# A late block's low part made in one VectorE pass instead of two, and one TensorE wait for it per block instead of two

## The chip, the cores and the metric

One Trainium2 chip, one core. The metric is the device time of the program in microseconds, from runs of the whole kernel; lower is better. One further execution was recorded by the hardware profiler, and all rows below are of that one.

## What is computed

`x` is 8192 x 128 and `adj` is 8192 x 8192, all fp32. Two layers, each followed by a layer norm over the 128 features:

```
msg     = x @ W0 + B0
weights = where(adj < 1, exp(-(1/adj - 1)**2 / (2 * 0.5**2)), 0)
x1      = layernorm(x + weights @ msg)

h       = proj(mobius_add(proj(mobius_matvec(W1, x1)), hyp_bias))
tan     = logmap0(h)
y       = adj @ tan
z       = expmap0(relu(logmap0(proj(expmap0(y)))))
out     = layernorm(x1 + proj(z))
```

The two products with an 8192 x 8192 matrix, `weights @ msg` and `adj @ tan`, are nearly all of the work. The second can only use rows of `tan` that the first has finished.

## The kernel before, in words

**Tiling.** `adj` is cut into 16 x 16 blocks. A block (i, b) is 512 rows by 512 columns, 1 MB, and lies in SBUF as a tile of 128 partitions x 2048 values (`T` = 4 slices of 128 x 512). Row i of blocks gives 512 rows of the result, kept turned in one PSUM bank of 128 x 512.

**First stage** (some 1475 us). All 256 blocks go through layer 0: SyncE loads the block, ScalarE takes a logarithm and two exponentials, VectorE two passes, TensorE multiplies. On the way, blocks of the second product whose columns of `tan` exist already are done as well ("early" blocks); their sums are put into DRAM (`part_dram`).

**Late stage** (the rest). 127 blocks of the second product are left. They are listed in `LATE` in the order of work, and this text calls them m = 0 to 126. They belong to 16 rows, taken in the order `ROWS`; this text calls them row 0 to row 15 by their place in that order. Two kinds of late block:

- fp32 blocks: m = 0 to 6 (all of row 0), and one late block of each of the 13 later rows that have six or more of them (`WHOLE = (5,)` is an index, counted from 0, into the row's list), such as m = 60, 68 and 75. TensorE multiplies the loaded tile as it is, 4 matmuls that appear as 8 in the trace (L1015).
- split blocks, 107 of them (`SPLIT`; j is a block's place in it). The tile is split into a high part that TensorE takes as fp32r and a low part, the remainder. ScalarE writes the high part (L514, a copy with rounding to `pair_hi`), VectorE the low part (L805, `pair - pair_hi` to `pair_lo`), and TensorE does three matmuls for each of the four slices (L1005 high x high, L1006 with `pair_lo`, L1007 with the low part of `tan`), 12 in all.

**Halves.** ScalarE and VectorE work on half tiles, 128 x 1024 (`HALVES`). `hi_ready` counts ScalarE's halves, `lo_ready` VectorE's. TensorE waits for a half of `lo_ready` before slice 0 and for the other before slice 2. Three buffers of each part (`NS` = 3): ScalarE writes half 0 of block j + 3 when TensorE has done half 0 of block j (`half_done`), and half 1 when TensorE has done all of block j. The loads of late blocks go round 7 buffers (`NA`) and wait for TensorE's end of the block seven before.

**Landings.** When a row's sums are complete, they "land": VectorE adds the early sums (L825, `o_t`; it waits for `row_done` of TensorE), TensorE turns the tile (L1022), ScalarE takes relu and two squares (L532 to L535), VectorE reduces (L829, L831), and then small operations go to and fro between VectorE (L834 to L851) and ScalarE (L538 to L545); VectorE adds x1 (L858, which also waits until the store of the row before, `out_y`, has left the tile `row`), takes the statistics (L864, L867) and the last scale (L871 to L877), and ScalarE writes the result (L554), which GpSimd stores (L415).

**Order in the late stage.** Each engine follows a table written out by hand in slots, two per block: slot 2m is the first half of block m, slot 2m + 1 the second. In a slot an engine does its half of the block and then the landing steps that are due. For row r the steps of VectorE are due at `LAND_FROM[r] + LAND_VECTOR[k]`, those of ScalarE at `LAND_FROM[r] + LAND_SCALAR[k]`. An instruction on an engine does not pass one ahead of it, so a landing step that waits holds up the next low part, and the other way round.

```
LAND_VECTOR = (4, 9, 10, 12, 14, 16, 16, 17, 22, 22)
LAND_SCALAR = (9, 13, 14, 21, 27)
...
LAND_FROM = [12, 34, 48, 62, 80, 94, 108, 124, 138, 158, 172, 186, 200, 218, 232, 252]
...
for slot in range(SLOTS + 1):
    if slot // 2 in SPLIT:
        split(slot // 2, slot % 2)
    for r, stage in due(slot, LAND_VECTOR):
        land(r, stage)
```

(The line `LAND_FROM` above shows the list's values; the program works it out from the row ends.)

Of the kernel before, what the change touches and what calls it, by code (L numbers as in the profile page):

```python
# [9 lines left out]
NB = N // BLK  # L10
T = BLK // P
NA = 7
# [100 lines left out]
def flushed(acc, n):  # L113

    return max([f + 1 for f, (at, a, _, _) in enumerate(FLUSHES) if a == acc and at <= n], default=0)


def late_row(r):
    return [b for q, b in LATE if q == r]
# [5 lines left out]
NS = 3  # L125
HALVES = (slice(0, T // 2), slice(T // 2, T))
# [25 lines left out]
def gnn_kernel(nc, x_cols, adj, w0, b0, w1, w1_cols, b1, eye, center, x1_dram, part_dram, out):  # L152
    f32 = mybir.dt.float32
    ALU = mybir.AluOpType
# [6 lines left out]
    with ExitStack() as ctx:  # L161
        f32r = mybir.dt.float32r

        def sb(name, shape, dtype=f32, stack=ctx):
            return stack.enter_context(nc.sbuf_tensor(name, shape, dtype))
# [4 lines left out]
        def sem(name):  # L170
            return ctx.enter_context(nc.semaphore(name))
# [4 lines left out]
        pair = [sb(f"pair{i}", [P, T, BLK]) for i in range(NA)]  # L176
# [26 lines left out]
        pair_hi = [sb(f"pair_hi{i}", [P, T, BLK], f32r) for i in range(NS)]  # L203
        pair_lo = [sb(f"pair_lo{i}", [P, T, BLK], f32r) for i in range(NS)]
# [39 lines left out]
        hi_ready = sem("hi_ready")  # L244
        lo_ready = sem("lo_ready")
# [49 lines left out]
        def late_count(m):  # L295

            r = LATE[m][0]
            if m + 1 == len(LATE) or LATE[m + 1][0] != r:
                return row_done, r + 1
            return late_done, m + 1 - r  # L300
# [5 lines left out]
        def late_loaded(m):  # L306

            return ((NB * NB + m) // NA + 1) * 16
# [258 lines left out]
        def _(dve):  # L567
            v = nc.vector
# [232 lines left out]
            def split(m, u):  # L801

                j = SPLIT.index(m)
                dve.wait_ge(hi_ready, 2 * j + u + 1)
                v.tensor_tensor(pair_lo[j % NS][:, HALVES[u], :], pair[(NB * NB + m) % NA][:, HALVES[u], :],  # L805
                                pair_hi[j % NS][:, HALVES[u], :].bitcast(f32), ALU.subtract).then_inc(lo_ready, 1)

            def last_lift():
                for k in range(2 * NB):
# [72 lines left out]
# [5 lines that stand above are left out]
# [3 lines left out]
        def _(pe):  # L890
# [99 lines left out]
            def late_layer1(m):  # L990
                r, b = LATE[m]
                row = late_row(r)
                acc = acc1[r % 2][:, :]
                if r < 2 and b == row[0]:
                    pe.wait_ge(part_ready, flushed(("acc1", r % 2), NB * NB + NB))
                if m in SPLIT:
                    j = SPLIT.index(m)
                    pe.wait_ge(tan_lo_ready, b + 1)
                    for t in range(T):
                        if t % (T // 2) == 0:  # L1000
                            pe.wait_ge(lo_ready, 2 * j + t // (T // 2) + 1)
                        hi, lo = tan_hi[:, b, t, :], tan_lo[:, b, t, :]
                        pair_h, pair_l = pair_hi[j % NS][:, t, :], pair_lo[j % NS][:, t, :]

                        mm(acc, hi, pair_h, start=(b == row[0] and t == 0), stop=False)  # L1005
                        mm(acc, hi, pair_l, start=False, stop=False)  # L1006
                        last = mm(acc, lo, pair_h, start=False, stop=(b == row[-1] and t == T - 1))  # L1007
                        if t == T // 2 - 1:
                            last.then_inc(half_done, 1)
                else:  # L1010
                    pe.wait_ge(adj_loaded[(NB * NB + m) % NA], late_loaded(m))
                    if r == 0:
                        pe.wait_ge(tan_ready, b + 1)
                    for t in range(T):
                        last = mm(acc, tan[:, b, t, :], pair[(NB * NB + m) % NA][:, t, :],  # L1015
                                  start=(b == row[0] and t == 0), stop=(b == row[-1] and t == T - 1))
                last.then_inc(late_count(m)[0], 1)
# [7 lines left out]
            for m, (r, b) in enumerate(LATE):  # L1025
                late_layer1(m)
                if m == 0:
                    lift(NB - 1)
                if 2 * m - LAND_TENSOR in LAND_FROM:
                    land(LAND_FROM.index(2 * m - LAND_TENSOR))  # L1030
# [33 lines left out]
```

## Time and profile before

| | |
|---|---|
| time, median of 3 runs | 1837.26 us (1832.62 to 1838.73) |
| the profiled execution: time | 1836.57 us |
| its span | 1834.7 us |
| mean granted TensorE clock | 0.991 of full speed |
| TensorE / VectorE / ScalarE busy, whole span | 95% / 92% / 93% |
| late stage, from the first split block to the last | 1475.0 to 1820.0 us |

The profile's own time is 1.9 us more than its span, and 0.7 us under the median of the runs. A row of the timeline gives the start, the duration, the engine, the line, what is written and read, and in brackets how long the engine had been idle and what ended that. Several equal instructions in a row are merged: "5.76 ... x5" is five that take 5.76 us from the start of the first to the end of the last. On VectorE an instruction can start before the one ahead has ended, so that spacing and duration differ. TensorE's weight loads are listed as PEld; the first load of a block (L1005) stands behind the block's wait and marks where TensorE begins it.

### The profile page before, as it was taken

To read this page: it belongs to the slowest core of one execution; us is meant where nothing else is said; L and a number is where in the kernel's file an instruction comes from. 1 tells how busy PE (TensorE), PEld (TensorE's weight loads), DVE (VectorE), ACT (ScalarE), POOL (GpSimd) and SP (SyncE) were. 2 spreads that over 40 slices of the span, in tenths; PEclk is the share of its full clock that TensorE was granted. 3 is DMA by queue.
4 is the path that set the end of the run, shared out by engine and by line. 5 is a ranking of instruction groups with operands and counts; after the bars stand their busy time and mean duration, and the time that the engine had idled before them with its cause. 6 is when DMAs were issued, how large, how long until landed. Compare 5 with 4: busy or idle time off the path is not lost.

```text
span 1834.7 us, 14897 instructions
## 1 busy us (share of the span) xinstructions
PE 1751.4 (95%) x4913; PEld 899.9 (49%) x4913; DVE 1697.1 (92%) x2178; ACT 1705.2 (93%) x1467; POOL 75.9 (4%) x126
## 2 busy tenths in 40 slices
PE   6877999999999999999999999999999999999996
PEld 3432434443444444444444444444444477777775
DVE  7999999999999999999999999999999699999997
ACT  8999999999999999999999999999999488878885
POOL 0000000100000000000000000000000000000000
PEclk8998999999999999999999999999999999999998
DMA  8556877987887877777776676767666699999994
GB/s 336 185 183 221 324 294 304 298 305 262 296 309 285 295 291 280 276 278 273 271 253 254 243 249 255 252 234 258 234 235 212 239 373 394 407 396 409 393 412 162
DMA packets 80253, 524.42 MB, mean 286 GB/s; under 512 B 9584, under 2 KB 10480, under 8 KB 20400
## 3 DMA queue, kind: packets, MB, share of 16 engines
q1 hardware_dynamic: 68688, 491.48, 70.4%
q0 software_dynamic: 11488, 31.99, 6.1%
q8 instruction: 39, 0.64, 0.1%
q14 instruction: 38, 0.31, 0.0%
HBM read 503.78 MB, written 19.66 MB: 285 GB/s over the span
## 4 chain that ended last, share of the span: by engine, by line
PE 56%; ACT 21%; DVE 16%; issue 5%; DMA 3%; SPq 0%; ACTq 0%
PE acc L923 23%; ACT wt L440 9%; PE acc L963 8%; ACT wt L446 7%; DVE wt L639 6%; DVE wt L633 6%; PE acc L1005 5%; PE acc L1006 5%; PE acc L1007 5%; PE acc L950 5%; ACT wt L434 4%; PE acc L1015 3%; DMA pair<-in_adj 3%; PE mx_ps L933 1%; PE turned L1022 0%
## 5 line engine op out<-in xcount | busy, mean ns | idle before, releaser
L923 PE MATMUL acc<-wt,msg 128*128 128x512 f32 x2048 | 924.1, 600 | 56.7 <-DVE wt L639 56.7
L633 DVE SCALAR_TENSOR_TENSOR wt<-pair,wt 128x2048 f32<-128x2048 f32 x256 | 585.4, 2287 | 81.9 <-ACT wt L440 81.1
L923 PEld LDWEIGHTS acc<-wt,msg 128*128 128x128 f32 x2048 | 386.3, 191 | 557.5 <-issue 475.5
L639 DVE SCALAR_TENSOR_TENSOR wt<-pair,wt 128x2048 f32<-128x2048 f32 x256 | 584.2, 2282 | 0.0
L434 ACT ACTIVATE wt<-pair 128x2048 f32<-128x2048 f32 x256 | 485.3, 1896 | 12.7 <-DMA pair<-in_adj 12.5
L446 ACT ACTIVATE wt<-wt 128x2048 f32<-128x2048 f32 x256 | 485.0, 1894 | 2.7 <-DVE wt L633 2.7
L440 ACT ACTIVATE wt<-wt 128x2048 f32<-128x2048 f32 x256 | 485.0, 1894 | 0.0
L963 PE MATMUL acc<-other,tan 128*128 128x512 f32 x648 | 291.3, 592 | 0.0
L514 ACT ACTIVATE pair_hi<-pair 128x1024 fp32r<-128x1024 f32 x214 | 218.8, 1054 | 45.0 <-PE acc L1007 40.9
L805 DVE TENSOR_TENSOR pair_lo<-pair,pair_hi 128x1024 fp32r<-128x1024 f32 x214 | 251.4, 1214 | 1.4 <-ACT pair_hi L514 1.1
L963 PEld LDWEIGHTS acc<-other,tan 128*128 128x128 f32 x648 | 122.8, 190 | 153.1 <-issue 153.1
L1005 PE MATMUL acc<-pair_hi,tan_hi 128*128 128x512 f32 x428 | 173.3, 405 | 0.0
L950 PE MATMUL acc<-pair,tan 128*128 128x512 f32 x384 | 172.6, 592 | 0.0
L1007 PE MATMUL acc<-pair_hi,tan_lo 128*128 128x512 f32 x428 | 166.8, 390 | 0.0
L1006 PE MATMUL acc<-pair_lo,tan_hi 128*128 128x512 f32 x428 | 166.6, 389 | 0.0
L950 PEld LDWEIGHTS acc<-pair,tan 128*128 128x128 f32 x384 | 72.9, 190 | 91.4 <-issue 91.4
L1005 PEld LDWEIGHTS acc<-pair_hi,tan_hi 128*128 128x128 f32 x428 | 80.4, 188 | 19.6 <-issue 3.8
L1006 PEld LDWEIGHTS acc<-pair_lo,tan_hi 128*128 128x128 f32 x428 | 80.4, 188 | 18.8 <-issue 3.1
L1007 PEld LDWEIGHTS acc<-pair_hi,tan_lo 128*128 128x128 f32 x428 | 80.3, 188 | 17.0
L1015 PE MATMUL acc<-pair,tan 128*128 128x512 f32 x160 | 71.3, 592 | 0.9 <-DVE tan L749 0.9
L382 POOL DMA_DIRECT2D early_sums<-part x43 | 32.4, 754 | 851.2 <-DVE part L762 794.9
L1015 PEld LDWEIGHTS acc<-pair,tan 128*128 128x128 f32 x160 | 30.1, 189 | 33.9 <-issue 32.9
(144 smaller groups left out, 663.1 us busy)
## 6 DMA issues: line engine op xcount, KB each, us to landing
pair<-in_adj SPq DMA_DIRECT2D x383, 1024.0 KB, 5.6
other<-in_adj SPq DMA_DIRECT2D x81, 1024.0 KB, 7.2
early_sums<-part POOLq DMA_DIRECT2D x43, 256.0 KB, 6.4
x_in<-in_x_cols POOLq DMA_DIRECT2D x16, 256.0 KB, 4.3
x_rows<-row POOLq DMA_DIRECT2D x16, 256.0 KB, 5.5
x_in<-x_rows POOLq DMA_DIRECT2D x16, 256.0 KB, 6.4
part<-early_sums POOLq DMA_DIRECT2D x16, 256.0 KB, 8.0
out_y<-row POOLq DMA_DIRECT2D x15, 256.0 KB, 6.6
```

The costliest lines, as they stand in the source:

```text
L434: nc.scalar.activation(wt[n % NX][:, :, :], pair[n % NA][:, :, :], ACT.Ln, bias=TINY_R).then_inc(ln_ready, 1)
L440: nc.scalar.activation(wt[n % NX][:, :, :], wt[n % NX][:, :, :], ACT.Exp, scale=-2.0).then_inc(inv_ready, 1)
L446: nc.scalar.activation(wt[n % NX][:, :, :], wt[n % NX][:, :, :], ACT.Exp, bias=-2.0, scale=4.0).then_inc(e_ready, 1)
L633: v.scalar_tensor_tensor(buf, pair[n % NA][:, :, :], 0.5, buf, ALU.subtract, ALU.mult).then_inc(z_ready, 1)
L639: v.scalar_tensor_tensor(buf, pair[n % NA][:, :, :], 1.0, buf, ALU.is_lt, ALU.mult).then_inc(w_ready, 1)
L805: v.tensor_tensor(pair_lo[j % NS][:, HALVES[u], :], pair[(NB * NB + m) % NA][:, HALVES[u], :], pair_hi[j % NS][:, HALVES[u], :].bitcast(f3 ...
L923: last = mm(acc0[odd][:, :], msg[:, b, t, :], wt[(i * NB + b) % NX][:, t, :], start=(b == 0 and t == 0), stop=(b == NB - 1 and t == T - 1))
L950: mm(acc1[i % 2][:, :], tan[:, b, t, :], pair[(i * NB + b) % NA][:, t, :], start=(b == OWN[i][0] and t == 0), stop=(b == OWN[i][-1] and t ...
L963: last = mm(sums[:, :], tan[:, c, t, :], other[j % NO][:, t, :], start=(n == taken[0][0] and t == 0), stop=(n == taken[-1][0] and t == T - 1))
L1005: mm(acc, hi, pair_h, start=(b == row[0] and t == 0), stop=False)
L1006: mm(acc, hi, pair_l, start=False, stop=False)
L1007: last = mm(acc, lo, pair_h, start=False, stop=(b == row[-1] and t == T - 1))
```

## The change

VectorE makes the low part of a late block in one instruction over the whole tile (128 x 2048), in the second slot of the block, behind both of ScalarE's halves. `lo_ready` counts blocks. TensorE waits for it once, before slice 0. ScalarE still works in halves; buffers, loads, the table of landings and the fp32 blocks (still index 5 of a row's list) are as before.

```diff
             def split(m, u):

                 j = SPLIT.index(m)
-                dve.wait_ge(hi_ready, 2 * j + u + 1)
-                v.tensor_tensor(pair_lo[j % NS][:, HALVES[u], :], pair[(NB * NB + m) % NA][:, HALVES[u], :],
-                                pair_hi[j % NS][:, HALVES[u], :].bitcast(f32), ALU.subtract).then_inc(lo_ready, 1)
+                if u == 1:
+                    dve.wait_ge(hi_ready, 2 * j + 2)
+                    v.tensor_tensor(pair_lo[j % NS][:, :, :], pair[(NB * NB + m) % NA][:, :, :],
+                                    pair_hi[j % NS][:, :, :].bitcast(f32), ALU.subtract).then_inc(lo_ready, 1)
...
                 if m in SPLIT:
                     j = SPLIT.index(m)
                     pe.wait_ge(tan_lo_ready, b + 1)
+                    pe.wait_ge(lo_ready, j + 1)
                     for t in range(T):
-                        if t % (T // 2) == 0:
-                            pe.wait_ge(lo_ready, 2 * j + t // (T // 2) + 1)
```

The landing steps keep their slots, so the pass over a block now stands behind those that lay between its halves. On VectorE around m = 62 to 64, where the landing of row 6 adds x1 and that of row 7 begins, the order before is (m = 62 reads pair3, m = 63 pair4, m = 64 pair5):

```order
L805 TENSOR_TENSOR pair_lo1<-pair3,pair_hi1 128x1024
L849 TENSOR_TENSOR s<-s 128x4
L850 TENSOR_SCALAR s<-s 128x4
L851 TENSOR_TENSOR s<-s 128x4
L858 SCALAR_TENSOR_TENSOR row<-x1_t,s,x_in 128x128 x4
L805 TENSOR_TENSOR pair_lo1<-pair3,pair_hi1 128x1024
L864 BN_STATS stats<-row 128x6 x4
L867 BN_AGGR moments<-stats 128x2 x4
L805 TENSOR_TENSOR pair_lo2<-pair4,pair_hi2 128x1024 x2
L805 TENSOR_TENSOR pair_lo0<-pair5,pair_hi0 128x1024
L825 TENSOR_TENSOR o_t<-acc1_1,part 128x512
L805 TENSOR_TENSOR pair_lo0<-pair5,pair_hi0 128x1024
```

and in the changed kernel (its lines behind the edit are one higher):

```order
L850 TENSOR_TENSOR s<-s 128x4
L851 TENSOR_SCALAR s<-s 128x4
L852 TENSOR_TENSOR s<-s 128x4
L859 SCALAR_TENSOR_TENSOR row<-x1_t,s,x_in 128x128 x4
L806 TENSOR_TENSOR pair_lo1<-pair3,pair_hi1 128x2048
L865 BN_STATS stats<-row 128x6 x4
L868 BN_AGGR moments<-stats 128x2 x4
L806 TENSOR_TENSOR pair_lo2<-pair4,pair_hi2 128x2048
L826 TENSOR_TENSOR o_t<-acc1_1,part 128x512
L806 TENSOR_TENSOR pair_lo0<-pair5,pair_hi0 128x2048
```

L858 (now L859), with its wait for the store of the row before, had half of block 62 ahead of it and has none now; L825 (now L826), with its wait for TensorE, had half of block 64 ahead of it and has none now.

At the start of the late stage, VectorE's order before, behind the last `tan_lo` (blocks 7, 8, 9, 10, ... read pair4, pair5, pair6, pair0):

```order
L805 TENSOR_TENSOR pair_lo0<-pair4,pair_hi0 128x1024 x2
L805 TENSOR_TENSOR pair_lo1<-pair5,pair_hi1 128x1024
L825 TENSOR_TENSOR o_t<-acc1_0,part 128x512
L805 TENSOR_TENSOR pair_lo1<-pair5,pair_hi1 128x1024
L805 TENSOR_TENSOR pair_lo2<-pair6,pair_hi2 128x1024 x2
```

In the changed kernel block 7 is one instruction there, which needs both of ScalarE's halves, then comes L826, and then blocks 8 and 9 whole.

## Rows read from the trace of the kernel before

**Rows 1.** Windows: the late stage; engines' busy us, granted clock, DMA share, GB/s.
```profile
1474.00:1820.00 346.00, 345.97 (x1454) 267.10 (x1452) 333.46 (x666) 275.45 (x439) 23.72 (x44) 1.00 0.96 383
```

**Rows 2.** Waits in the late stage, 1474 to 1820: total us, times, longest.
```profile
ACT pair_hi L514 <- PE acc L1007: 40.9, 77, 2.9
...
PEld acc L1005 <- issue: 3.8, 14, 0.7
...
DVE row L858 <- DMA out_y<-row: 2.0, 4, 0.7
DVE pair_lo L805 <- ACT pair_hi L514: 1.1, 6, 0.3
PEld turned L1022 <- DVE o_t L825: 0.9, 3, 0.4
```

**Rows 3.** The page's costliest groups: xcount | busy us, mean ns | idle before.
```profile
L633 DVE SCALAR_TENSOR_TENSOR wt<-pair,wt 128x2048 f32<-128x2048 f32 x256 | 585.4, 2287 | 81.9 <-ACT wt L440 81.1
...
L514 ACT ACTIVATE pair_hi<-pair 128x1024 fp32r<-128x1024 f32 x214 | 218.8, 1054 | 45.0 <-PE acc L1007 40.9
L805 DVE TENSOR_TENSOR pair_lo<-pair,pair_hi 128x1024 fp32r<-128x1024 f32 x214 | 251.4, 1214 | 1.4 <-ACT pair_hi L514 1.1
```

**Rows 4.** Timeline, the start of the late stage: ScalarE, VectorE, TensorE's weight loads.
```profile
1473.27 7.68 ACT L514 ACTIVATE pair_hi<-pair 128x1024 fp32r<-128x1024 f32 x8
...
1475.03 3.48 DVE L805 TENSOR_TENSOR pair_lo<-pair,pair_hi 128x1024 fp32r<-128x1024 f32 x3
...
1476.36 0.19 PEld L1005 LDWEIGHTS acc<-pair_hi,tan_hi 128*128 128x128 f32 x1 [0.67 <-issue]
```

**Rows 5.** Timeline of VectorE: landing of row 6 and start of row 7's, blocks 61 to 64.
```profile
1627.27 2.33 DVE L805 TENSOR_TENSOR pair_lo<-pair,pair_hi 128x1024 fp32r<-128x1024 f32 x2
...
1630.79 1.14 DVE L858 SCALAR_TENSOR_TENSOR row<-x_t,s,x_in 128x128 f32<-128x128 f32 x4 [0.72 <-DMA out_y<-row]
1631.85 1.22 DVE L805 TENSOR_TENSOR pair_lo<-pair,pair_hi 128x1024 fp32r<-128x1024 f32 x1
...
1634.18 3.46 DVE L805 TENSOR_TENSOR pair_lo<-pair,pair_hi 128x1024 fp32r<-128x1024 f32 x3
1637.56 0.68 DVE L825 TENSOR_TENSOR o_t<-acc,part 128x512 f32<-128x512 f32 x1
1638.16 2.35 DVE L805 TENSOR_TENSOR pair_lo<-pair,pair_hi 128x1024 fp32r<-128x1024 f32 x2
```

**Rows 6.** Timeline of TensorE's weight loads: where blocks 62, 63 and 64 begin.
```profile
1633.71 0.19 PEld L1005 LDWEIGHTS acc<-pair_hi,tan_hi 128*128 128x128 f32 x1
...
1636.43 0.19 PEld L1005 LDWEIGHTS acc<-pair_hi,tan_hi 128*128 128x128 f32 x1
...
1639.70 0.19 PEld L1005 LDWEIGHTS acc<-pair_hi,tan_hi 128*128 128x128 f32 x1
```

**Rows 7.** Timeline of VectorE: landing of row 9's start, blocks 81 to 83; later blocks 87, 88.
```profile
1685.51 0.69 DVE L825 TENSOR_TENSOR o_t<-acc,part 128x512 f32<-128x512 f32 x1
1686.12 5.76 DVE L805 TENSOR_TENSOR pair_lo<-pair,pair_hi 128x1024 fp32r<-128x1024 f32 x5
...
1703.46 1.22 DVE L805 TENSOR_TENSOR pair_lo<-pair,pair_hi 128x1024 fp32r<-128x1024 f32 x1
...
1707.51 2.35 DVE L805 TENSOR_TENSOR pair_lo<-pair,pair_hi 128x1024 fp32r<-128x1024 f32 x2
```

**Rows 8.** Timeline of TensorE's weight loads: where blocks 81, 87 and 88 begin.
```profile
1688.36 0.19 PEld L1005 LDWEIGHTS acc<-pair_hi,tan_hi 128*128 128x128 f32 x1
...
1704.60 0.19 PEld L1005 LDWEIGHTS acc<-pair_hi,tan_hi 128*128 128x128 f32 x1
...
1708.03 0.19 PEld L1005 LDWEIGHTS acc<-pair_hi,tan_hi 128*128 128x128 f32 x1
```

**Rows 9.** Timeline of VectorE: block 53's first half and the landing step behind it.
```profile
1602.14 1.22 DVE L805 TENSOR_TENSOR pair_lo<-pair,pair_hi 128x1024 fp32r<-128x1024 f32 x1
1603.65 0.17 DVE L838 TENSOR_SCALAR s<-s 128x4 f32<-128x4 f32 x1 [0.28 <-ACT s L542]
```

## The prediction

> **What bounds the kernel now.** I read the windows first. The edit touches only the late stage, and there TensorE is busy for the whole 346 us at a granted clock of 1.00, while VectorE is busy for 333.5 of them [rows 1]. The reader is to see two engines close together: VectorE has 12.5 us to spare over 107 split blocks and 16 landings. The table of waits comes next: TensorE waited for its operands 3.8 + 0.9 us in all, and ScalarE, which is not the bound, 40.9 us for TensorE [rows 2]. So the late stage goes at TensorE's pace, and nothing that makes VectorE cheaper can give more than those 4.7 us. The question is whether the low part still comes in time. For that I laid the timeline of VectorE beside the points where TensorE begins a block. A block begins every 2.72 us (1636.43 less 1633.71 [rows 6]), an fp32 block gives VectorE a rest, and just ahead of it, or behind a landing, the second half is ready only after TensorE has begun the block: block 63 begins at 1636.43 [rows 6] and its second half ends at 1634.18 + 1.13 + 1.22 = 1636.5 [rows 5]; block 88 begins at 1708.03 [rows 8] and its second half ends at 1707.51 + 1.22 = 1708.7 [rows 7]. The second half may be late by up to 1.36 us, half a block, today. After the change it may not be late at all.
>
> **What is removed.** 214 passes over 128x1024 become 107 over 128x2048. A half takes 1.214 us [rows 3], and 512 values take 0.68 [rows 5], so another 1024 cost 1.06: 2.28 for the whole. The nearest row of that size, L633, has 2.287 us [rows 3]. Bounds: 2.28, and twice a half, 2.43. I take 2.28, since a row of the same size and type stands there. But halves overlap in the trace: five of them take 5.76 us [rows 7], that is one each (5.76 - 1.22) / 4 = 1.135 us. VectorE is therefore occupied for 2.27 us by two halves and for about 2.20 by a whole pass (the same overlap of 0.08), and saves 0.07 us a block, 7.5 us in all. All of it lies beside TensorE's work.
> The Trainium skill (VectorE: DVE Perf Modes, the section on the TRN2 errata) says that each instruction pays SBUF's latency once, so that few large tiles beat many small ones, and gives (N + 151) / 0.96 ns, which makes two halves 2.45 us and one pass 2.29. By that rule the saving would be 0.16 us a block, 16.8 in all, and an estimate by it would put the time some 6 us under mine, since four to seven passes lie ahead of each stall below. The row of five passes, 1.135 apart, speaks for 0.07.
> TensorE loses 107 of its 214 waits. Its spacing of 2.72 us per block has the second wait inside it and 12 equal steps, so I put that at nothing; the most it could give is the 4.7 us above.
>
> **What is added: lateness.** The whole pass needs both of ScalarE's halves, stands behind the landing steps that lay between the halves, and TensorE needs all of it at slice 0. From the end of a pass to TensorE's first load I take 0.1 us (1475.03 + 1.22 = 1476.25 to 1476.36 [rows 4]). Three kinds of place lose time.
>
> *The start.* TensorE already waits 0.67 us for block 7's first half [rows 4]. ScalarE's second half ends at 1473.27 + 0.95 + 1.05 = 1475.3 (its eight passes take 7.68 us, so they are 0.95 apart [rows 4]). The whole pass runs from there to 1477.6, and TensorE begins at 1477.7 in place of 1476.36: **1.3 us**.
>
> *A landing step that waits for others.* Before, VectorE had half a block to do ahead of it; now it sits idle there, and does 1.1 us more behind it. The landing of row 6: L858 begins at 1630.79, released by the store of row 5 after a wait of 0.72 [rows 5]. It can't begin sooner. The pass over block 62 runs from 1631.85 to 1634.1 (before: half of it, to 1633.07), TensorE begins at 1634.2 where it began at 1633.71 [rows 6], 0.5 later. Block 63 is ready 1.07 - 0.07 = 1.0 later than before, 1637.5, and TensorE begins at 1637.6, 1.2 later. Block 64 is ready at 1639.38 + 0.93 = 1640.3, in time for 1639.70 + 1.2. The landing costs **1.2 us**.
> The landing of row 9: L825 begins at 1685.51 [rows 7], when TensorE has finished row 8. The pass over block 81 then runs to 1688.4, 1.07 later than its second half ended. VectorE is without a gap from there to block 88, and each pass gives back 0.07: block 87 is ready at 1704.68 + 1.07 - 0.42 = 1705.3 for a start at 1704.60 [rows 7, 8], 0.8 late with the 0.1; block 88 at 1708.72 + 1.07 - 0.49 = 1709.3 for 1708.03, **1.4 us** late.
> Some landings wait for ScalarE as well: L838 behind block 53's first half was released at 1603.65 [rows 9]; without that half ahead of it VectorE waits from 1602.14 on, 1.5 us.
>
> *The same working at the other landings*, from their timelines, with the store's landing as the earliest start of L858: rows 1 to 14 lose 1.4, 1.6, 0.5, 0, 1.1, 1.2, 0.9, 0 (the little that row 8 loses is in row 9's), 1.4, 0.9, 1.4, 1.1, 0.1 and 0.4, together 12.0. A loss isn't carried on: VectorE rests by up to 1.2 us at the next L825, and a TensorE that is late only moves the others with it. Nor is it made good, since TensorE has no slack. Row 15 lands as before.
>
> **Sum.** 1836.6 + 1.3 + 12.0 = 1849.9 us for the profiled execution; the median of the runs shown is 0.7 above it. I give 1850. Costed at nothing: ScalarE (hidden in its 40.9 us of waiting for its buffers; if that were gone, 1.06 us per half would count), and the loads, 7 buffers deep, which wait for TensorE and move with it.
>
> **Rivals.** About 0.3% (5.5 us) is what a measurement of this kernel can tell from no change.
> 1. *The lateness is absorbed.* VectorE would run further ahead behind each fp32 block and the savings would cover the landings. For it: block 81's second half ends at 1686.12 + 1.22 = 1687.3, 1.0 ahead of TensorE's 1688.36 [rows 7, 8]. Against it: the waits on the store and on the row's end pin VectorE in time, whatever it saves. Then only the start is left: 1838. Chance 0.14.
> 2. *Faster.* If VectorE were what TensorE follows, 7.5 us would come off, 1829; TensorE waited only 4.7 us, so at most 1832. Chance 0.02, with anything else that is faster.
> 3. *VectorE becomes the bound of whole rows.* Should a landing wait three times, for the store, the row's end and ScalarE (1.1 + 0.5 + 1.4 = 3.0 us), fourteen cost 42 us; VectorE has 12.5 spare and 7.5 saved, so 22 us are missing and TensorE follows: 1836.6 + 1.3 + 22 = 1860. It decides as soon as the idle time of VectorE in the late stage is gone. A pass of 2.43 us works the same way, as it costs 0.08 more a block instead of giving back 0.07. Chance 0.16.
> 4. *The edit does not reach the trace*, because VectorE waits for ScalarE's second half anyway: no, it waited for ScalarE only 1.1 us in all [rows 2].
>
> **How the numbers follow.** The forecast, 1850, has 0.68. Its own uncertainty: every landing's loss is a difference of two nearly equal times, known to some 0.3 us, and passes may cost 0.15 more than taken. The low end is the start and a quarter of the landings' sum, 1841; the high end is the third rival, 1860. Under 1841 lie the first two rivals. Faster by over 0.3%: 0.02. Within 0.3% (up to 1842.8): 0.14 for the first rival and 0.02 from the forecast's low edge, 0.16. Slower: 0.82.
>
> **What would show it.** L806 with 107 instructions of about 2.28 us. Waits of TensorE's L1005 in the late stage at 10 us or more where 3.8 stand now, most of them behind VectorE's L806, at blocks 7, 63 and 88 among others, and hardly any in the seven blocks behind an fp32 block. VectorE idle ahead of L859 and L826. The late stage longer by 13 us, the first stage unchanged, granted clock still 1.00. I am wrong if TensorE shows no new wait (rival 1), if VectorE has less idle time than before and TensorE waits at nearly every block (rival 3), or if the time went into the first stage.

## The result and the profile after

The changed kernel takes 1847.88 us (median of 4 runs, 1845.38 to 1848.77) against 1835.27 us for the kernel before (median of 4 runs, 1832.62 to 1838.73): ratio 1.0066, 95% interval 1.0054 to 1.0078. It is slower by some 12.6 us. The prediction added 13.3 us (1.3 and 12.0) to the profiled execution; its rounded 1850 lies 14.7 above the median of before given here, 1835.27, and 2.1 above the measured time. The changed kernel's profiled execution took 1848.77 us with a span of 1847.0.

The windows of the late stage in the changed kernel, to be laid beside [rows 1]:

```profile
1474.00:1832.00 358.00, 351.03 (x1454) 266.30 (x1452) 329.20 (x559) 276.98 (x438) 23.67 (x44) 1.00 0.94 369
```

TensorE has as many matmuls as before, but is busy for 351.0 of 358.0 us where it was busy for all of 346. VectorE has 4.3 us less work and 28.8 us of idle time where it had 12.5. The granted clock is 1.00 in both. The stretch is 12 us longer, but only 7 of them stand as idle time of TensorE: the ends of matmuls are modelled in this profile, and the rest stands as busy. What TensorE lost is therefore read from the starts of its blocks, below. The table of waits of the changed kernel, 1474 to 1835 (total us, times, longest), beside [rows 2]:

```profile
ACT pair_hi L514 <- PE acc L1007: 53.0, 93, 3.1
...
PEld acc L1005 <- issue: 17.5, 35, 2.0
...
DVE o_t L826 <- PE acc L1007: 8.5, 7, 2.9
...
PE acc L1005 <- DVE pair_lo L806: 6.8, 14, 1.2
...
DVE s L839 <- ACT s L542: 4.5, 5, 1.3
DVE pair_lo L806 <- ACT pair_hi L514: 4.2, 9, 0.5
...
DVE row L859 <- DMA out_y<-row: 3.8, 4, 1.2
```

TensorE's loads at a block's start (L1005) waited 3.8 us and now wait 17.5; its matmuls there wait 6.8 for the low part, which is partly the same time. Of the waits at L1005, 13 of 0.24 us each stand behind an fp32 block in both kernels, with the low part ready long before (by 1.4 us or more in the kernel before); they are not waits for VectorE. Without them it is 0.7 us before and 14.4 now. VectorE in its turn waits longer for the row's end (L826), ScalarE (L839, L806) and the store (L859).

The page's groups of the changed kernel, beside [rows 3]:

```profile
L806 DVE TENSOR_TENSOR pair_lo<-pair,pair_hi 128x2048 fp32r<-128x2048 f32 x107 | 242.2, 2282 | 4.5 <-ACT pair_hi L514 4.2
```

The whole pass takes 2.282 us, as taken (2.28). Two of them behind each other, in the timeline below, take 4.48, so they are 2.20 apart: 0.07 less than two halves.

**Where the time went.** I cut the run at TensorE's first load of block 7 and its last load of block 126. Before, these are at 1476.36 [rows 4] and here:

```profile
1819.36 0.19 PEld L1007 LDWEIGHTS acc<-pair_hi,tan_lo 128*128 128x128 f32 x1
```

so this stretch takes 343.00 us. In the changed kernel:

```profile
1477.37 0.19 PEld L1005 LDWEIGHTS acc<-pair_hi,tan_hi 128*128 128x128 f32 x1 [2.01 <-issue]
...
1831.59 0.19 PEld L1007 LDWEIGHTS acc<-pair_hi,tan_lo 128*128 128x128 f32 x1
```

that is 354.22, 11.2 more. The load of block 7 had waited 0.67 us [rows 4] and now waits 2.01, 1.3 more. The first stage came out 0.3 shorter in this execution (block 7 begins 1.0 later, not 1.3). 11.2 + 1.3 - 0.3 = 12.2, and the spans differ by 12.3. So all of it is in the two places that the sum named, the start and the landings.

The place where the landing of row 9 begins and where its blocks 87 and 88 come, in the changed kernel (VectorE, then TensorE's loads), beside [rows 7, 8]:

```profile
1692.97 0.69 DVE L826 TENSOR_TENSOR o_t<-acc,part 128x512 f32<-128x512 f32 x1 [1.17 <-PE acc L1007]
1693.58 2.28 DVE L806 TENSOR_TENSOR pair_lo<-pair,pair_hi 128x2048 fp32r<-128x2048 f32 x1
...
1710.64 2.28 DVE L806 TENSOR_TENSOR pair_lo<-pair,pair_hi 128x2048 fp32r<-128x2048 f32 x1
...
1714.61 4.48 DVE L806 TENSOR_TENSOR pair_lo<-pair,pair_hi 128x2048 fp32r<-128x2048 f32 x2
```

```profile
1695.97 0.19 PEld L1005 LDWEIGHTS acc<-pair_hi,tan_hi 128*128 128x128 f32 x1
...
1713.04 0.19 PEld L1005 LDWEIGHTS acc<-pair_hi,tan_hi 128*128 128x128 f32 x1 [0.88 <-issue]
...
1717.01 0.19 PEld L1005 LDWEIGHTS acc<-pair_hi,tan_hi 128*128 128x128 f32 x1 [0.74 <-issue]
```

VectorE stands idle for 1.17 us ahead of L826, where it had a half pass to do. The pass over block 81 ends at 1695.86, 0.11 before TensorE's load. That over block 87 ends at 1712.92 and TensorE begins at 1713.04; that over block 88 (the first of the two) at 1716.89 and TensorE begins at 1717.01. In all three TensorE follows 0.11 to 0.12 us behind VectorE: it waited. Block 81 began 7.61 later than before, block 87 8.44, block 88 8.98, and block 80, ahead of them, 7.46.

### The profile page after: what moved, and what is told of

Same layout as the page of the kernel before. It is cut to its first block, busy times and chain, and to the rows that moved or that the text cites. A ratio compares the mean times of both kernels' runs of the same rounds, so it can differ in the third digit from the quotient of the medians.

```text
span 1847.0 us, 14790 instructions
## 1 busy us (share of the span) xinstructions
PE 1757.3 (95%) x4913; PEld 899.1 (49%) x4913; DVE 1693.7 (92%) x2071; ACT 1706.7 (92%) x1467; POOL 75.7 (4%) x126
## 4 chain that ended last, share of the span: by engine, by line
PE 48%; DVE 21%; ACT 21%; issue 5%; DMA 4%; SPq 0%; ACTq 0%; DVEq 0%
PE acc L924 23%; ACT wt L440 9%; PE acc L964 8%; ACT wt L446 7%; DVE wt L639 6%; PE acc L951 6%; DVE wt L633 5%; DVE pair_lo L806 4%; ACT wt L434 4%; DMA pair<-in_adj 3%; PE acc L1005 3%; PE acc L1007 3%; PE acc L1006 3%; PE acc L1015 2%; DMA out_y<-row 2%
## 5 line engine op out<-in xcount | busy, mean ns | idle before, releaser
L434 ACT ACTIVATE wt<-pair 128x2048 f32<-128x2048 f32 x256 | 485.3, 1896 | 13.0 <-DMA pair<-in_adj 12.9
L806 DVE TENSOR_TENSOR pair_lo<-pair,pair_hi 128x2048 fp32r<-128x2048 f32 x107 | 242.2, 2282 | 4.5 <-ACT pair_hi L514 4.2
L1005 PE MATMUL acc<-pair_hi,tan_hi 128*128 128x512 f32 x428 | 174.4, 407 | 7.0 <-DVE pair_lo L806 6.8
L1005 PEld LDWEIGHTS acc<-pair_hi,tan_hi 128*128 128x128 f32 x428 | 80.3, 188 | 33.5 <-issue 17.5
```

Of the source, the lines that this page charges most:

```text
L434: nc.scalar.activation(wt[n % NX][:, :, :], pair[n % NA][:, :, :], ACT.Ln, bias=TINY_R).then_inc(ln_ready, 1)
L806: v.tensor_tensor(pair_lo[j % NS][:, :, :], pair[(NB * NB + m) % NA][:, :, :], pair_hi[j % NS][:, :, :].bitcast(f32), ALU.subtract).then_i ...
```

## The experiments

All were compared with the kernel before, run on the same chip as the experiment. "Over before" is the difference of the medians, from 4 to 12 runs of each changed kernel. "Stretch" is the time from TensorE's first load of block 7 to its last load of block 126 in the profiled execution, and "start" the wait recorded at block 7 beyond the 0.67 of before; both come from the timeline as above. They leave out the first stage, whose length differs by several us between executions.

| kernel | over before, us | ratio, 95% interval | start | stretch less 343.0 |
|---|---|---|---|---|
| the change | 12.6 | 1.0054 to 1.0078 | 1.3 | 11.2 |
| e1_one_wait | 4.2 | 1.0010 to 1.0029 | 1.1 | 2.9 |
| e2_second_slot | 4.7 | 1.0016 to 1.0034 | 0 | 4.6 |
| e7_halves_one_wait | 13.9 | 1.0060 to 1.0084 | 1.1 | 14.6 |
| e3_first_slot | 25.3 | 1.0119 to 1.0147 | 1.3 | 22.7 |
| e6_turn_later | 42.6 | 1.0214 to 1.0241 | 1.3 | 40.8 |
| e5_store_step_later | 10.7 | 1.0043 to 1.0066 | 1.3 | 10.0 |
| e9_second_row_tile | 9.4 | 1.0033 to 1.0058 | 1.3 | 8.1 |
| e4_low_last | 1.3 | 0.9997 to 1.0014 | -0.4 | 1.0 |
| e8_three_more_split | 3.3 | 1.0012 to 1.0029 | -0.4 | 4.2 |
| e10_whole_30 | 0.3 | 0.9993 to 1.0012 | 0 | 1.4 |

### One wait, halves kept (e1_one_wait)

```diff
-                    for t in range(T):
-                        if t % (T // 2) == 0:
-                            pe.wait_ge(lo_ready, 2 * j + t // (T // 2) + 1)
+                    pe.wait_ge(lo_ready, 2 * j + 2)
+                    for t in range(T):
```

> VectorE's two halves stay where they were; only TensorE's wait is moved: one wait per block, for both halves. If the losses come from the whole block being asked for at slice 0, TensorE loses what the second halves were behind its block starts in the trace before (1.02 at block 7, 0.69 at 26, 1.02 at 36, 0.38 at 67, 0.34 at 74, 0.69 at 88, 0.68 at 105, plus 0.1 each), 4 to 6.5 us more than before, about half of the change's loss. If the losses come from how VectorE's pass is placed behind landing steps that wait, this one stays within 1.5 us of before.

Measured 4.2 us, the low edge of the expectation. In its timeline block 7 begins later (a wait of 1.81 in place of 0.67), and blocks 26, 36, 88 and 105 lose 0.6, 0.4, 0.6 and 0.7, blocks 25, 59 and 87 another 0.2, 0.4 and 0.2; block 67 loses nothing and 74 nothing. As I read it, TensorE's earlier losses give VectorE's second halves room later on, so that they don't all add up.

### Halves in the second slot (e2_second_slot)

```diff
-                dve.wait_ge(hi_ready, 2 * j + u + 1)
-                v.tensor_tensor(pair_lo[j % NS][:, HALVES[u], :], pair[(NB * NB + m) % NA][:, HALVES[u], :],
-                                pair_hi[j % NS][:, HALVES[u], :].bitcast(f32), ALU.subtract).then_inc(lo_ready, 1)
+                for half in (0, 1) if u == 1 else ():
+                    dve.wait_ge(hi_ready, 2 * j + half + 1)
+                    v.tensor_tensor(pair_lo[j % NS][:, HALVES[half], :], pair[(NB * NB + m) % NA][:, HALVES[half], :],
+                                    pair_hi[j % NS][:, HALVES[half], :].bitcast(f32),
+                                    ALU.subtract).then_inc(lo_ready, 1)
```

> Two halves as before, TensorE waits by half as before, but both halves stand in the block's second slot, behind the landing steps, as the whole pass does in the change. If placement alone made the loss: 10 to 13 us over before, with waits at the same blocks as in the change. If placement and the whole-block wait are needed together (my theory: the first half is then 1.1 us earlier than the whole, and the second is wanted 1.36 us later): 0 to 3 us over before. The start costs nothing here: block 7's first half can run as before.

4.7 us, above what I expected (0 to 3) and far under the 10 that placement alone would cost. Placement has a price of its own even where TensorE may begin on half a low part.

### Both, without the longer pass (e7_halves_one_wait)

The edit is that of e2_second_slot and that of e1_one_wait together; against the change, only the pass is cut in two.

> The change with the pass cut in two again and nothing else: both halves in the second slot, TensorE waits once, for both. Against the change it has 107 passes of VectorE more. At 0.07 us a block, with four to seven blocks ahead of each late one, 3 to 6 us slower than the change: 15 to 18 over before. By the Trainium skill's rule (VectorE: DVE Perf Modes, the section on the TRN2 errata) 0.16 us a block, 7 to 11 slower. If the two parts, place and one wait, don't add up beyond what each cost alone (4.2 and 4.7 us), it is 9 over before.

13.9 us over before, 1.3 over the change, with intervals that overlap; in the profiled executions start and stretch together are 15.7 against the change's 12.6, 3.1 more. The expectation by 0.07 us a block was 15 to 18 over before, and it was too high. What the one longer pass is worth is not settled by this: the medians can't be told apart, and the single pair of profiled executions says 3 us. The two parts don't add up: 4.2 and 4.7 apart, 13.9 together. My reading is that a first half that may be used early covers the lateness of placement, and halves placed early cover a wait for the whole; without both covers TensorE sees all of it.

### The whole pass ahead of the landing steps (e3_first_slot), and TensorE's turning a block later (e6_turn_later)

```diff
-                if u == 1:
+                if u == 0:
                     dve.wait_ge(hi_ready, 2 * j + 2)
```

> The change, with the whole pass in the block's first slot, ahead of the landing steps that it now stands behind. By my theory L859's wait for the store and L826's wait for TensorE get a pass ahead of them again and cost nothing; left are the start (1.0) and the places where the second half was late without a landing step between the halves (36, 67, 74, 105: 0.3 to 0.9 each): 2 to 4 us over before. If the size of the pass or the one wait is the cause whatever the order, it stays at 9 to 12 over before. If VectorE waits for ScalarE's second half instead, its idle time ahead of L806 grows from 4.2 us to over 15.

25.3 us over before: my theory as it stood falls here. I had counted what VectorE does late for TensorE's matmuls, and not what it does late for TensorE's turning of a landed row. Waits of this kernel, 1474 to 1865:

```profile
DVE pair_lo L806 <- ACT pair_hi L514: 24.9, 24, 1.5
...
PEld turned L1022 <- DVE o_t L826: 18.8, 12, 2.9
...
PEld acc L1005 <- issue: 12.7, 26, 2.0
```

and the landing of row 8, VectorE and then TensorE's loads:

```profile
1665.11 2.26 DVE L806 TENSOR_TENSOR pair_lo<-pair,pair_hi 128x2048 fp32r<-128x2048 f32 x1
1667.28 0.68 DVE L826 TENSOR_TENSOR o_t<-acc,part 128x512 f32<-128x512 f32 x1
```

```profile
1668.02 0.42 PEld L1022 LDWEIGHTS turned<-eye_sb,o_t 128*128 128x128 f32 x4 [1.86 <-DVE o_t L826]
```

`o_t` now stands behind a whole pass, and TensorE, whose instructions don't pass each other either, waits for it and holds up its next block. So the slot that the change leaves L826 in, ahead of the pass, costs idle time, and the other costs more.

That is not all of it. Laid beside the kernel before, 15.2 of the 22.7 us arise at the blocks that stand directly behind a turning (2.9 at block 88 and 2.3 at block 26, for instance), and 7.5 at others, 1.3 each at blocks 40, 63, 78, 89 and 109. The third outcome of the expectation came as well: VectorE's idle time ahead of L806 is 24.9 us where the change has 4.2, since in the first slot the pass needs ScalarE's second half a slot sooner. Such a wait stands two blocks ahead of blocks 40, 63, 78 and 109. This is the pass over block 61:

```profile
1633.22 2.29 DVE L806 TENSOR_TENSOR pair_lo<-pair,pair_hi 128x2048 fp32r<-128x2048 f32 x1 [1.43 <-ACT pair_hi L514]
```

How much of the 15.2 us at the turnings also comes from these waits stays open. The next kernel moved TensorE's turning away from it:

```diff
-LAND_TENSOR = 2
+LAND_TENSOR = 4
```

> The whole pass in the block's first slot (that kernel lost 25 us), with TensorE's turning of a landed row one block later. There TensorE waited up to 2.9 us at L1022 for VectorE's L826, which had got a whole pass ahead of it, at nearly each landing, 1.3 to 1.7 us a time. If that is where those 25 us are, 16 to 20 of them go: 5 to 9 us over before. If VectorE's 25 us of waiting for ScalarE's second half are the cause, it stays at 20 or more over before.

42.6 over before. By the number that is the second outcome ("20 or more"), but the loss did not stay, it rose by 17. The wait at L1022 did go (1.2 us, once, is left), but ScalarE needs the turned tile next:

```profile
ACT x_t L532 <- PE turned L1022: 50.6, 16, 7.0
PEld acc L1005 <- issue: 45.9, 45, 2.4
```

While it waits it makes no high parts, and VectorE's wait for them at L806 rose to 32.1 us; that TensorE lacks those blocks later is my reading of the two. This run moved a wait and did not take one away, so it doesn't tell how much of the 25 us came from L1022; that rests on the block starts of e3_first_slot alone.

### The store's wait: its step later (e5_store_step_later), its cause removed (e9_second_row_tile)

```diff
-LAND_VECTOR = (4, 9, 10, 12, 14, 16, 16, 17, 22, 22)
+LAND_VECTOR = (4, 9, 10, 12, 14, 17, 17, 17, 22, 22)
```

> The change, with VectorE's steps 5 and 6 of a landing (L850 to L859, the one that waits for the store) one slot later, behind the block's whole pass and not ahead of it. My theory: the pass of that block comes 1.1 us or more earlier, the wait for the store (3.8 us in all) has a pass ahead of it again, and the losses of the landings of rows 2, 5, 9, 11 and 14 shrink by 0.6 to 1 each: 7 to 9 us over before where the change has 12.5. If the store's wait and its place don't matter: 12 to 13 over before.

10.7, between the two outcomes; the stretch is 1.2 us shorter than the change's and not 3 to 5. The store's wait is gone from the table of waits, but L806's waits for ScalarE rose from 4.2 to 7.0, and the losses moved by a block: blocks 25 and 87, which lose 0.8 each in the change, lose nothing, and blocks 26 and 88 behind them lose 1.5 each where they lost 0.6. Three landing steps (L850 to L868) now stand together ahead of those passes. So this run doesn't tell what the store's wait costs by itself. The other kernel takes the cause away: rows land in two tiles by turns (the second is a piece of `part` that is free by then), and a store has a whole row more to leave:

```diff
+        spare = part[:, NSTAGE - 1, :].rearrange("p (t f) -> p t f", t=T)
+
+        def out_row(i):
+
+            return row[:, :, :] if i % 2 == 0 else spare
...
-                    if i > 0:
-                        dve.wait_ge(out_stored, i * 16)
+                    if i > 1:
+                        dve.wait_ge(out_stored[i % 2], i // 2 * 16)
```

> The change with a second tile for a landed row, so that VectorE's L859 no longer waits for the store of the row before. In the change that wait is 3.8 us in four landings (rows 2, 5, 11 and 14). My theory: each of the four gives back most of its wait, 0.6 to 1.2 us, so that from TensorE's first split block to its last matmul it takes 2.5 to 3.8 us less than the change's 354.2, and the time is 8 to 10 us over before. If VectorE only meets the next wait instead (the row's end, or ScalarE), it is 12 over before and the stretch within 1 us of the change's.

9.4 over before, 3.2 under the change with intervals that just overlap, and a stretch of 351.08 against 354.22, 3.1 less: as expected.

```profile
1476.69 0.19 PEld L1012 LDWEIGHTS acc<-pair_hi,tan_hi 128*128 128x128 f32 x1 [2.01 <-issue]
...
1827.77 0.19 PEld L1014 LDWEIGHTS acc<-pair_hi,tan_lo 128*128 128x128 f32 x1
```

The block starts say where. In the change, the four landings with a wait for the store (rows 2, 5, 11 and 14; 0.75, 1.21, 0.66 and 1.16 us on VectorE) lose 0.7, 0.9, 0.6 and 0.9 us more than here, and the other rows lose the same in both to 0.1. So some 3 of the change's 11.2 us in the landings are the store's wait, which reaches TensorE almost in full.

### The low part wanted later (e4_low_last)

```diff
-                    pe.wait_ge(lo_ready, j + 1)
-                    for t in range(T):
-                        hi, lo = tan_hi[:, b, t, :], tan_lo[:, b, t, :]
-                        pair_h, pair_l = pair_hi[j % NS][:, t, :], pair_lo[j % NS][:, t, :]
-
-                        mm(acc, hi, pair_h, start=(b == row[0] and t == 0), stop=False)
-                        mm(acc, hi, pair_l, start=False, stop=False)
-                        last = mm(acc, lo, pair_h, start=False, stop=(b == row[-1] and t == T - 1))
-                        if t == T // 2 - 1:
-                            last.then_inc(half_done, 1)
+                    for t in range(T):
+                        if t % (T // 2) == 0:
+                            pe.wait_ge(hi_ready, 2 * j + t // (T // 2) + 1)
+                        pair_h = pair_hi[j % NS][:, t, :]
+                        mm(acc, tan_hi[:, b, t, :], pair_h, start=(b == row[0] and t == 0), stop=False)
+                        mm(acc, tan_lo[:, b, t, :], pair_h, start=False, stop=False)
+                    pe.wait_ge(lo_ready, j + 1)
+                    for t in range(T):
+                        last = mm(acc, tan_hi[:, b, t, :], pair_lo[j % NS][:, t, :], start=False,
+                                  stop=(b == row[-1] and t == T - 1))
+                        if t == 0:
+                            last.then_inc(half_done, 1)
```

> The change, with TensorE's 12 matmuls of a block in another order: the eight that read the high part first, behind waits on ScalarE's halves, then the wait for the low part and the four that read it. The low part is wanted 8 x 0.227 = 1.8 us later; the largest wait for it in the change was 0.9 beyond its time, so all of them go: within 1 us of before, or up to 1.5 under it, since the wait of 0.67 at block 7 goes too. If it stays over 5 us above before, the loss has another source than the low part's lateness (the 107 fewer waits, loads, the longer pass).

1.3 us over before, a ratio that can't be told from 1 (0.9997 to 1.0014), a little outside the 1 us expected.

```profile
1475.87 0.19 PEld L1004 LDWEIGHTS acc<-pair_hi,tan_hi 128*128 128x128 f32 x1 [0.24 <-issue]
```

VectorE's whole passes, their places and the single wait for the low part are all those of the change. The moment at which TensorE wants the low part moved by 1.8 us, and 11 of the 12.6 us are gone. (Two more things moved: TensorE waits for ScalarE's halves itself, and ScalarE's first buffer comes free after nine matmuls and not after six; neither gives TensorE anything earlier.) The order was not tried on the kernel before by itself. There it could end the 0.67 us at block 7 and hardly more, by the waits above. So the low part's lateness makes the loss, all but the last 1.3 us, which can't be told from nothing.

### Can the saved VectorE time be used? (e10_whole_30, e8_three_more_split)

e10_whole_30 makes the whole pass where no landing step lies between the halves and the block isn't among the late ones, 30 blocks in all, and keeps halves elsewhere:

```diff
+STEPS_BETWEEN = {at + n for at in LAND_FROM for n in LAND_VECTOR} | {2 * m for m in (7, 26, 36, 67, 74, 88, 89, 105)}
...
+                whole = 2 * m not in STEPS_BETWEEN
+                if whole and u == 0:
+                    return
+                if whole:
+                    dve.wait_ge(hi_ready, 2 * j + 2)
+                    v.tensor_tensor(pair_lo[j % NS][:, :, :], pair[(NB * NB + m) % NA][:, :, :],
+                                    pair_hi[j % NS][:, :, :].bitcast(f32), ALU.subtract).then_inc(lo_ready, 2)
+                    return
```

> The whole pass in only 30 of the 107 blocks, those that have no landing step between their halves and aren't among the late ones; all others as before. Their whole pass is ready before TensorE begins the block by the trace of before, save perhaps a few next to a late one. VectorE saves 30 x 0.07 = 2.1 us. If VectorE's time were worth anything: 1 to 2 us under before. By my theory TensorE has no wait left to give: 1 us under to 1.5 us over before.

0.3 over before, interval 0.9993 to 1.0012: worth nothing, as expected. In the profiled execution the stretch is even 1.4 us longer, 0.6 of it at block 88. e8_three_more_split is e4_low_last with the `LAND_VECTOR` of e5_store_step_later and three fp32 blocks split as well:

```diff
-SPLIT = [m for m, (r, b) in enumerate(LATE) if r > 0 and late_row(r).index(b) not in WHOLE]
+SPLIT = [m for m, (r, b) in enumerate(LATE) if r > 0 and (r in (1, 9, 15) or late_row(r).index(b) not in WHOLE)]
```

> An attempt at a version better than both: TensorE's low-part matmuls last, the store's step one slot later, and the fp32 block of rows 1, 9 and 15 split too, since a split block takes TensorE 2.72 us and an fp32 block 3.43. If VectorE has room for three more passes of 2.2 us, 3 x 0.7 = 2 us under before at best. If VectorE has no room there, each costs up to 2.9 us of its lead, and the time is 0 to 4 us over before.

3.3 over before. TensorE waits for the low part again:

```profile
PEld acc L1008 <- DVE pair_lo L806: 5.4, 6, 1.8
```

Of these 5.4 us, 4.1 lie at blocks 15, 78 and 125, three or four blocks behind the newly split ones. The fp32 blocks cost TensorE 0.7 us each and are VectorE's rest, and VectorE can't spare these three. Whether it could spare one of them, and what the moved landing step costs here, was not tried apart. No version tried beats the kernel before.

## Why the prediction was right, and where not

**The bound.** TensorE sets the pace of the late stage and had no wait to give: e10_whole_30 saves VectorE time and gains nothing, and no kernel that saved VectorE time came out faster. Right, though the ceiling of 4.7 us was too high: 3.1 of it are the 13 idle times behind fp32 blocks, in which TensorE did not wait for VectorE.

**The price of a pass.** 2.28 us taken, 2.282 measured; 2.20 apart as taken. The rule of the Trainium skill (VectorE: DVE Perf Modes, the section on the TRN2 errata) gives 2.29 for the single pass, which the trace bears out; its 0.16 us a block for two halves against one is not what back-to-back passes save here, as the spacing shows (1.135 and 2.20: 0.07). By the rule e7_halves_one_wait would have lost 7 to 11 us to the change, and by 0.07 a block 3 to 6; it lost 1 to 3. So what the saving gives back at the stalls is at most what 0.07 a block makes of it, and the rule's price is too high here.

**TensorE's dropped waits**, costed at nothing: a block still takes 2.72 us where it isn't late (1642.47 less 1639.75, blocks 62 and 63 of the changed kernel).

**The start.** 1.3 us forecast, 1.3 measured.

**The landings.** 12.0 forecast, 11.2 measured. By rows 1 to 14, as forecast: 1.4, 1.6, 0.5, 0, 1.1, 1.2, 0.9, 0, 1.4, 0.9, 1.4, 1.1, 0.1, 0.4. As measured, from the block starts of the two traces, each row's share counted from the first split block behind one fp32 block to that behind the next (rows 8 and 9 share a stretch, put down to row 9): 1.5, 1.7, 0.2, 0, 1.7, 0.7, 0.7, 0, 1.5, 0.2, 2.0, 0.2, 0 and 0.9. The rows with a loss are mostly the forecast ones, and for eight of fourteen the size is within 0.3. But six rows miss by 0.5 to 0.9, in both directions. Three of them were taken 1.7 too small together and three 2.1 too large, so that the sum, only 0.8 off, is nearer than its terms were: that part is luck. Where two landings meet in a stretch, a miss can also lie in how blocks are given to rows, which the prediction does not show.

The landing of row 9, worked out in full, came out nearly as forecast: blocks 87 and 88 were to be 0.8 and 1.4 late, and beside block 80 they lost 1.0 and 1.5. (The row that TensorE finishes ahead of that L825 is row 9 itself, not row 8.)

One of the misses is the other step that was worked out in full, the landing of row 6. L859 and L826 in the changed kernel, and where TensorE begins blocks 62 and 63:

```profile
1635.34 1.14 DVE L859 SCALAR_TENSOR_TENSOR row<-x_t,s,x_in 128x128 f32<-128x128 f32 x4
...
1642.89 0.69 DVE L826 TENSOR_TENSOR o_t<-acc,part 128x512 f32<-128x512 f32 x1 [0.84 <-PE acc L1007]
```

```profile
1639.75 0.19 PEld L1005 LDWEIGHTS acc<-pair_hi,tan_hi 128*128 128x128 f32 x1
...
1642.47 0.19 PEld L1005 LDWEIGHTS acc<-pair_hi,tan_hi 128*128 128x128 f32 x1
```

L859 did not wait for the store, blocks 62 and 63 were in time (no wait), and what that landing lost, 0.7 us where 1.2 were forecast, came behind L826, at blocks 64, 65 and 67. The prediction said "It can't begin sooner", and fixed the store to TensorE's time. In the change GpSimd issued that store 5.29 us later than before (at 1628.23 instead of 1622.94), while TensorE was 6.04 later by then, and the store took 6.4 us instead of 7.7 (before, then the change):

```profile
out_y<-row POOLq DMA_DIRECT2D x1, 256.0 KB, 7.7
...
out_y<-row POOLq DMA_DIRECT2D x1, 256.0 KB, 6.4
```

Together that is 2.0 us in hand. Why it was quicker isn't shown; the stores of rows 0 to 13 took between 4.6 and 7.8 us before, and VectorE's wait for them fell in rows 2, 5, 11 and 14. That the wait costs what the mechanism says is shown by e9_second_row_tile, 3.1 us for 3.8 of waiting; in which row it falls could not be read from the trace before.

**The rivals.** The lateness was not absorbed. The whole-row bound by VectorE didn't come: 28.8 us of its late stage are idle. In e8_three_more_split, with three more passes, TensorE lacks single blocks, but that rival's sign, no idle time left on VectorE, didn't come there either: 12.9 us of idle time are left (1474 to 1820).

**The signs.** 107 passes of 2.28 us, 17.5 us of waits at L1005, idle time ahead of L859 and L826, 12.3 us more in all with the first stage hardly changed and the clock at 1.00: as named. Two missed. Block 63 did not wait. And the prediction wanted hardly any waits in the seven blocks behind an fp32 block, since that block gives VectorE a rest: there TensorE lost 6.9 of the 11.2 us, for instance 0.4 and 0.7 at blocks 55 and 56, three and four behind the fp32 block 52. The rest doesn't help where a landing step behind it waits for the store or for the row's end; the prediction had said so itself against its first rival.

**What was missing.** The working had TensorE's matmuls as VectorE's only customer. e3_first_slot, expected at 2 to 4 and measured at 25, shows another one, L1022, behind which 15 of its 22.7 us arise. The change leaves L1022 alone, because L826 keeps its slot ahead of the pass: TensorE's one wait there, 1.2 us in the landing of row 15, is in the kernel before as well.

## What to carry to other kernels

Where two engines are busy for nearly all of a stage, lay the end of each producer's piece beside the start of its consumer: pieces that are late by less than the consumer's own first half become losses as soon as the pieces are joined. Joining two instructions also moves the joint one behind whatever stood between them; ask of each of those what it waits for, and who waits for it. If the joint form is wanted all the same, let the consumer begin with work that doesn't need it: here the order of 12 matmuls was worth 11 us.

## What the runs showed of the hardware

On VectorE, an fp32 subtraction that writes fp32r takes 1.214 us over 128x1024 and 2.282 over 128x2048, and back to back the next starts some 0.08 us before the one ahead has ended (1.135 and 2.20 apart). TensorE's first load of a block stood 0.11 to 0.12 us behind the end of the pass that it waited for, at all 28 blocks of the changed kernel that began late. The granted clock stayed at 1.00 through waits of up to 2.0 us.
